# Two attention layers on eight cores: the denominators of the preceding head move behind the value products of step 1

### What is the reference?

```python
x_norm = group_norm(x)                               # 512 channels x 1024 tokens
q, k, v = split(einsum(x_norm, qkv_w) + qkv_b)       # 8 heads x 64 channels
attn = softmax(einsum('bhdi,bhdj->bhij', q * scale, k), axis=-1)
out = einsum('bhij,bhdj->bhdi', attn, v)
x = x + einsum(out, proj_w) + proj_b
```

### What was edited?

In heads 2, 4 and 6 the `D` moves from the end of step 2 to the end of step 1, behind the value products there. In heads 1, 3 and 5 the `D` moves from between the score tiles of step 1 to behind its value products, and the two `K` projections move from before those value products to behind the `D`. The last head is as it was. No instruction is added or dropped.

```diff
-EVEN_STEPS = ['MM,,,', 'MM,,M,', 'M,M,M,D', ',MM,M,', ',,,', 'MM,M,,M', 'M,,,R', ',,R,']
-ODD_STEPS = [',,,QQ', ',D,KK,', ',,M,M', ',M,M,', ',,MMM,', 'mM,,M,', 'R,M,M,M', 'm,M,M,R']
+EVEN_STEPS = ['MM,,,', 'MM,,M,D', 'M,M,M,', ',MM,M,', ',,,', 'MM,M,,M', 'M,,,R', ',,R,']
+ODD_STEPS = [',,,QQ', ',,,DKK', ',,M,M', ',M,M,', ',,MMM,', 'mM,,M,', 'R,M,M,M', 'm,M,M,R']
```

### Where does the old version spend its time?

How to read it: one execution, slowest core, us unless ns; L and a number is a source line. 1 busy time by engine, 2 the same in 40 slices (tenths; PEclk the granted TensorE clock), 3 DMA queues, 4 the chain that set the end, 5 groups by cost and what they waited for, 6 DMA issues and landing times.

```text
span 528.8 us, 6566 instructions; the slowest of 8 cores (527.2 to 528.8 us)
## 1 busy us (share of the span) xinstructions
PE 521.2 (99%) x2325; PEld 329.8 (62%) x2325; DVE 365.5 (69%) x566; ACT 300.2 (57%) x519; POOL 258.4 (49%) x144
## 2 busy tenths in 40 slices
PE   7899999999999999999999999999999999999997
PEld 5478666556655665545788875765566566555465
DVE  4777637775777587848783863587668766884873
ACT  2653659447945784572157655764586559556410
POOL 3720381966298529570062009276908880947000
PEclk9999999999999999999999999999999999999999
DMA  8120010100010100021010001010001000000004
GB/s 217 63 81 1 1 40 21 40 6 15 21 41 11 50 21 0 14 87 42 0 40 1 1 0 41 10 53 0 22 15 46 0 22 20 2 0 21 0 1 159
DMA packets 8960, 16.18 MB, mean 31 GB/s; under 512 B 2144, under 2 KB 5216, under 8 KB 8928
## 3 DMA queue, kind: packets, MB, share of 16 engines
q1 hardware_dynamic: 8784, 15.50, 9.8%
q10 hardware_dynamic: 144, 0.26, 0.1%
HBM read 10.51 MB, written 2.10 MB: 24 GB/s over the span
## 4 chain that ended last, share of the span: by engine, by line
PE 96%; DMA 1%; issue 1%; DVE 1%; POOL 0%; SPq 0%; POOLq 0%
PE bank L1010 31%; PE bank L1197 22%; PE bank L1182 13%; PE bank L1079 12%; PE bank L1187 11%; PE bank L1041 2%; PE bank L1085 2%; PE bank L1097 1%; DMA x_res<-x 1%; PE bank L1105 0%; PE bank L1091 0%; DVE stats L802 0%; POOL rstd L566 0%; DVE probs L840 0%; PE bank L1120 0%
## 5 line engine op out<-in xcount | busy, mean ns | idle before, releaser
L727 ACT ACTIVATE probs<-bank 128x512 f32<-128x512 f32 x256 | 143.1, 599 | 103.4 <-PE bank L1187 102.1
L786 DVE TENSOR_REDUCE mx<-bank 128x1 f32<-128x512 f32 x256 | 163.5, 685 | 55.2 <-PE bank L1079 53.2
L600 POOL TENSOR_TENSOR sum_pool<-sum_pool,probs 128x1024 f32<-128x1024 f32 x68 | 163.1, 2399 | 6.5 <-ACT probs L727 2.1
L1197 PE MATMUL bank<-probs,v_sb 128*64 128x512 f32 x512 | 121.3, 602 | 0.0
L600 POOL TENSOR_TENSOR sum_pool<-sum_dve,probs 128x1024 f32<-128x1024 f32 x14 | 33.4, 2388 | 173.7 <-ACT probs L727 165.3
L1182 PE MATMUL bank<-q_hh,k_lh 128*128 128x512 f32 x256 | 105.9, 414 | 0.0
L1187 PE MATMUL bank<-q_lm,k_h 65*128 65x512 f32 x256 | 101.6, 397 | 0.0
L1079 PE MATMUL bank<-k_lh,q_hh 128*128 128x512 f32 x256 | 88.0, 406 | 0.0
L1197 PEld LDWEIGHTS bank<-probs,v_sb 128*64 128x64 f32 x512 | 32.1, 136 | 60.3 <-issue 41.9
L1182 PEld LDWEIGHTS bank<-q_hh,k_lh 128*128 128x128 f32 x256 | 48.4, 189 | 32.5 <-issue 18.7
L1079 PEld LDWEIGHTS bank<-k_lh,q_hh 128*128 128x128 f32 x256 | 46.7, 189 | 28.2 <-issue 11.4
(11 more groups left out here) (79 smaller groups left out, 587.2 us busy)
## 6 DMA issues: line engine op xcount, KB each, us to landing
w_stage<-weights SPq DMA_DIRECT2D x15, 512.0 KB, 3.6
recips<-dens SPq DMA_DIRECT2D x96, 32.0 KB, 1.8
y<-x_res SPq DMA_DIRECT2D x8, 256.0 KB, 2.3
x_res<-x SPq DMA_DIRECT2D x3, 512.0 KB, 10.7
sum_pool<-weights SPq DMA_DIRECT2D x1, 512.0 KB, 11.9
x_res<-x ACTq DMA_DIRECT2D x1, 256.0 KB, 5.5
x_res<-x SPq DMA_DIRECT2D x1, 256.0 KB, 5.3
par<-params SPq DMA_DIRECT2D x1, 28.0 KB, 7.5
```

Source lines behind the costliest of these rows:

```text
L600: gp.tensor_tensor(sum_pool[:, :], (sum_dve if first else sum_pool)[:, :], probs_of(layer, h, tile)[:, :], ALU.add).then_inc(adds_pool, 1)
L727: sc.activation(probs_of(layer, h, j)[:, half_of(n)], bank[SCORE_BANKS[g % 3]][:, :], ACT.Exp, scale=SCALE).then_inc(exps_done, 1)
L786: v.reduce_max(mx[:, t, n:n + 1], ps[:, :], axis=AX.X).then_inc(dve_drained, 1)
L1197: done = mm(o_ps[h % 2][rows_of(half), :], v_sb[:, j, h * D:(h + 1) * D], probs_of(layer, h, j)[:, half_of(half)], start=(j == 0), stop=(j ...
```

### How long did it take before?

| | before |
|---|---|
| measured, median of 3 (lowest to highest) | 530.08 us (529.91 to 530.4) |
| span of the profiled execution, slowest core | 528.8 us (cores 527.2 to 528.8) |
| TensorE matmul busy | 521.2 us (99%) |
| VectorE busy | 365.5 us (69%) |
| ScalarE busy | 300.2 us (57%) |
| GpSimd busy | 258.4 us (49%) |
| granted TensorE clock, median of either die | 1.000 |
| chain that ended last | TensorE 96% |

### What was expected?

The prediction took TensorE, busy 99% of the span, to bound the kernel. 530.1 us plus 9.0 us of odd-head waits less 2.8 us of saved type changes made 536.3 us, forecast as 536.0 us, range 532.5 to 538.5 us.

### What happened to the run time?

The changed kernel takes 537.93 us (median of 4, 537.61 to 538.47) against 530.08 us: 7.85 us slower.

The account below looks back on a forecast made before the run.

Parts of the forecast that it names:

- TensorE's own sequence decides: Whole kernel: TensorE is busy 99% of the span, so changes count by what they add to or take from its sequence.
- The second M of step 2 would wait 1.05 us for ScalarE's first copy of the key half: Odd heads, step 2: TensorE reaches that M at 88.13, the copy ends at 89.16, a wait of 1.05 us.
- Later waits would add 0.2 and 0.3 us, 1.5 us a head with the first: Odd heads, second score tiles of steps 3 and 4: late step 2 exponentials add 0.2 and 0.3 us; 9 us over 6 heads.
- If ScalarE copies sooner, the loss is gone and the time is 527.3 us: Odd heads, second key copy: its wait is hidden, only saved type changes remain, 527.3 us; chance of faster 0.12.
- Joining the denominators to a value block would save 0.23 us, 12 times: Denominators joined to value blocks: a change of type in and out saved, about 0.23 us, 12 times, 2.8 us.
- GpSimd would be done in time for the even heads' earlier denominators: Even heads, moved denominators: GpSimd ends its adds in time, so no wait there.
- The sum: Whole kernel: 530.1 + 9.0 - 2.8 = 536.3 us, forecast as 536.0 us, slower; chance of slower 0.85.

### Why was the prediction right in its direction and low in its size?

The main cause: the kernel became 7.85 us slower (530.08 to 537.93 us) because the odd heads' key projections now end right ahead of step 2, without the value products that used to give ScalarE time for the second key half. Moving only these projections behind the values, with the denominators left in place, made it 2.0% slower, about 10.6 us (ratio 1.0200, 1.0171 to 1.0229), and putting a value block back between them and the second score tile for the next head's row maxima (an M) brought the changed kernel to 0.2% above the time before (ratio 1.0020, 1.0005 to 1.0036).

- **TensorE's own sequence decides.** Held. Its busy time rose by 1.2 us only, and the span of the profiled execution grew by 7.1 us; the difference is waiting. The granted clock was 1.000 in both (median of either die), so the clock has no part in it.

- **The second M of step 2 would wait 1.05 us for ScalarE's first copy of the key half.** The wait is there, once in each odd head, six times; its cost was mis-sized, and this is most of what the forecast was low by. The profile counts 1.01 us of idle time (6.0 us in all), but that leaves out the tail of the matmul before it: by starts the M came 1.17 us late (1.40 us behind the first M in place of 0.23 us), as one copy takes 0.62 us and not half of the pair's 1.14, and the M starts about 0.1 us after the copy's end (89.66 to 89.75). The matmul behind it then follows at 0.31 us and not at 0.23 us. A run shows the cost by itself: with the last copy of the key half, which nobody needs yet, moved behind the exponentials of step 4, only this wait was left, and an odd head was 1.02 us longer than before, so 1.23 us with the 0.21 us that the moved denominators give back.

- **Later waits would add 0.2 and 0.3 us, 1.5 us a head with the first.** The size of the later waits held: taking them away by that same run gave 0.52 us back in head 3 (24.55 to 24.03). The whole loss of an odd head was 1.75 us with the projections moved alone (23.01 to 24.76), where 1.05, 0.2 and 0.3 make 1.55, rounded to 1.5. What releases the last of them was told wrongly: the second score tile of step 4 waits for the first exponential of step 3 and not for those of step 2. From 87.61 to 92.30 ScalarE works without a real gap on the key half (2.56 us), two exponentials, a weight cast and that exponential, and only then can the tile start, 4.93 us after step 2 did.

- **If ScalarE copies sooner, the loss is gone and the time is 527.3 us.** This was given as the way to the other side. It did not happen, and the runs speak against its price. With the M's own wait cut from 1.01 to 0.47 us by an earlier copy the kernel was not faster (ratio 1.0179 for 1.0135), as the total of ScalarE's queue stayed. With that wait untouched but 0.57 us of ScalarE's work moved behind the stretch it was faster (1.0097). With the copy hidden by a value block moved from step 1 to step 2 the time went back to 1.0020 (1.0005 to 1.0036), but not below the old one, as the new place brought 2.2 us of other waits. The Trainium skill, page "Perfetto Trace Analysis", section "Tensor Engine Instruction (MATMUL, LD_WEIGHTS)", says that ScalarE runs its instructions strictly first in, first out. By that rule a copy that nobody needs yet still holds up the exponential behind it; the trace agrees, since moving that copy let the tile of step 4 start 0.41 us sooner.

- **Joining the denominators to a value block would save 0.23 us, 12 times.** Nearly held in number, in part by luck. With the even heads' denominators moved alone an even head shrank by 0.21 us (21.25 to 21.04), and the kernel measured 0.9977 (0.9963 to 0.9991) of the time before; in the odd heads the saving is the difference of 1.75 and 1.54, again 0.21 us. Twelve make 2.5 us where 2.8 were forecast. The working took 0.43 us for the denominators' own time and the rest of 0.66 us for the change of type. They take 0.57 us in either place, and behind them a slow step of 0.11 us had not been counted: two misses that nearly cancel.

- **GpSimd would be done in time for the even heads' earlier denominators.** Held: no wait of TensorE for `sum_pool` is in the trace after, and with only those denominators moved the kernel did not get slower.

- **The sum.** Forecast 9.0 - 2.8, so 536.3 us, given as 536.0 us; measured terms 10.4 (6 x 1.74) - 2.5, so 7.9 us and 538.0 us. Of the 1.9 us missing from the forecast, about 1.1 are the cost of the M's wait (6 times 1.23 for 1.05), 0.3 the smaller saving, and the rest is rounding: 1.55 to 1.5 in each odd head and 536.3 to 536.0.

What stays open: whether an earlier first copy and a later last copy together would bring the changed kernel to the old time was not tried. With the first copy early, a third wait showed up, 0.34 us for VectorE's part of the same key half, so it need not.

### What carries over to other kernels?

When work of the busiest engine is moved, look at what stood behind it: a block that seems to be only a consumer of time may be the cover over another engine's work. Its worth is set by that engine's whole in-order queue, up to the last item for which the busy engine has to wait, and not by the first wait alone. Before trying to shorten the first of several waits on one queue, look whether a later one would only grow by as much; shortening the queue ahead of the last of them helped here, reordering it did not. Then take the half of a change that gains, here the even heads' denominators, without the half that pays for it.

### What did the runs show of the hardware that was not expected?

A lone block of plain-fp32 denominators among fp32r matmuls cost 0.21 us more than the same block joined to other fp32 matmuls. Before the change it started 0.32 us behind its fp32r neighbour; the fp32r matmul behind it started 0.57 us after it and the next one 0.34 us later, where neighbours are 0.23 us apart.

That slow first step is not a matter of the type alone. It is also seen after waits between fp32r matmuls: 0.31 us from 89.75 to 90.06, and 0.34 us from 92.34 to 92.68, in the kernel after. In both cases the weight load (PEld) of the first matmul starts together with it (within 0.03 us), where among neighbours it starts about 0.22 us ahead. The first two rows are from the kernel before, the third from the kernel after.

```profile
80.89 0.19 PEld L1182 LDWEIGHTS bank<-q_hh,k_lh 128*128 128x128 f32 x1 [0.41 <-issue]
81.23 0.40 PE L1187 MATMUL bank<-q_lm,k_h 65*128 65x512 f32 x1
...
92.34 0.19 PEld L1182 LDWEIGHTS bank<-q_hh,k_lh 128*128 128x128 f32 x1 [0.49 <-ACT probs L727]
```

Whether the late weight load is the reason for the slow step was not tested. Either way a wait of TensorE costs more than the idle time that the profile gives for it: 1.17 us by starts and 0.08 us behind it, where the profile says 1.01 us.
